# Float32 projections as three fp32r products of high and low parts, with one buffer for q, k and v

## The chip, the cores and the metric

The kernel runs on one core of one Trainium2 chip. The metric is the device time of one execution in microseconds (us), lower is better. Engines are named TensorE (PE; PEld is its weight load), VectorE (DVE), ScalarE (ACT), GpSimd (POOL) and SyncE (SP).

## The reference, cut to what matters

64 recordings of 125 frames with 256 features go through: a convolution of width and stride 2 with a layer norm (63 tokens of 256 features each); a causal attention with 16 heads on the layer-normed tokens, added to the residual; then, on a second layer norm, a block that sums a dense path (attention with residual and norm, gated feed-forward of 1024) and a sparse path (top 2 of 8 experts). The weights of both attentions and of the router are 256 wide, and all products are float32:

```python
h = _L0_tok_ref(x, ...)
h = h + _L0_attn_ref(_layernorm(h), Wq, bq, Wk, bk, Wv, bv, Wo, bo)
h = h + _L0_ffn_ref(_layernorm(h), wq, wk, wv, wo, w1, w2, w3, ..., router_w, ew1, ew2, ew3)
...
q = (x @ wq).reshape(b, s, H, hd)
k = (x @ wk).reshape(b, s, H, hd)
v = (x @ wv).reshape(b, s, H, hd)
...
h = x + rmsnorm(o @ wo, attn_norm_w)
probs = jax.nn.softmax(xt @ router_w, axis=-1)
```

## The kernel before, in words

A recording's 63 tokens fill a slot of 64. Two slots make a tile of 128 rows, four tiles a group of 512 rows (`T` = 4, `GT` = 512), and there are `G` = 8 groups. Features are two chunks of 128 (`C` = 2). The kernel has a first phase, in which the groups pass through convolution, both attentions, router and dense feed-forward, and a second phase (from about 1130 us of the span) with the experts and the final sums, which the change doesn't touch.

The first phase is a software pipeline written out by hand. Each engine runs `half(ga, gb)`: part A of group `ga` (convolution, layer norms, first attention, queries, keys and router logits of the second attention) interleaved with part B of group `gb` (rest of the second attention, routing, dense feed-forward). `pipeline` calls `half(0, None)`, then seven turns of a hardware loop `half(g + 1, g)`, then `half(None, G - 1)`. The order of the calls in `half` is each engine's order; semaphores join the engines. Attention `a` is 0 or 1.

What one turn does, in PE's order (`half` from L906 on): `turn_x` transposes the input (L721); `score` and `values` of attention 1; four tiles of `conv`, between them `turn_p`, `weigh` and `score` of attention 1; `turn_o(1)`, `project_o(1)`; `turn_n(0)`, `queries(0)`, `place_rows`, `keys(0)`, `values(0)`; `turn(hd)`; the scores of attention 0 between eight units of `ups` and `down`; `turn_o(0)` and `project_o(0)` between them; `turn_n(1)`, `down(gb, 7)`, `queries(1)`, `keys(1)`, `route`.

The products in question are made by `project` (L715) as float32 matmuls. Queries and keys: four products each of 128x128 by 128x512 per attention, from `attnw` and the transposed rows `nT`. Values and output: eight products each of 128x128 by 128x256, from `nT` or `oT` and `attnw`. Router: eight products with 8 columns. The products of `ups` (L871 to L873) are each made as three fp32r products already, of high and low parts.

The other engines around it: ACT copies `nT` (`evac_n`, L540), q (`evac_q`, L549), the values of attention 1 (`evac_v`, L559) and `oT` (`evac_o`, L566) out of PSUM, and takes squares of the output product (L588). DVE, in its own order: `scale` (L1124, L1197), `shift` (L1200 and the statistics, L1113 to L1117), `normalise` (L1124), `route_top` (L1236 to L1255), `scaled` (L1182) and the sum `hd` (L1358), `take_places` (L1261 to L1270), `evac_k` (L1156 or L1160), `evac_v` (L1210), low parts of `hd` (L1368), then `before`, `hidden` and `after` in turn, `residual` (L1220) and the next normalisation. POOL makes the powers for the norms (L402, L404), the masked keys (L421), sums, and sends rows to the experts (L431). SP loads x two groups ahead and saves y.

Each attention has its own `qE`, `kT` and `v` buffers. PSUM has eight banks; queries go to banks 6 and 7 for attention 0 and to 0 and 1 for attention 1, keys to 4 and 5, and `nT` comes from banks 0 and 1.

## Time and profile before

| | us |
|---|---|
| median of 3 runs (lowest, highest) | 1404.16 (1400.17, 1404.39) |
| the profiled execution | 1401.67 |
| its span from first to last instruction | 1399.7 |
| PE busy, matmuls | 1178.8 (84%) |
| DVE busy | 734.7 (52%) |
| ACT busy | 449.9 (32%) |
| POOL busy | 388.7 (28%) |

Times in rows are microseconds from the start of the span, then the duration, unless marked otherwise. A count (x16) says that neighbouring records of one form were merged. The end of a matmul is modelled and reaches past the start of the next one, so a pace is read from start to start. A float32 matmul of the program leaves two records, an fp32r one leaves one. In brackets stands how long the engine sat idle before, and whose work ended that. The granted clock is the share of TensorE's full clock: 1.00 is 2.4 GHz and 0.50 is 1.2 GHz.

### The profile page before, as it was taken

What the parts mean: (1) busy time and instruction counts of PE and PEld (TensorE: products, weight loads), DVE (VectorE), ACT (ScalarE), POOL (GpSimd) and SP (SyncE); (2) the same over time, 40 slices, a digit from 0 to 9 for tenths busy, and PEclk for the clock granted to TensorE, in tenths of its full rate; (3) what the DMA queues carried; (4) which work ended last, traced back from release to release, by engine and by line L of the source; (5) the groups of instructions that cost most, each with busy time, mean ns of one, the idle gap of its engine ahead of it and who ended that gap; (6) DMA issues with size and microseconds to landing.
All of it is one profiled execution on the core that took longest, in us unless ns stands there. A gap on an engine that the chain in (4) does not pass through costs nothing.

```text
span 1399.7 us, 23599 instructions
## 1 busy us (share of the span) xinstructions
PE 1178.8 (84%) x7680; PEld 901.7 (64%) x7681; DVE 734.7 (52%) x1782; ACT 449.9 (32%) x947; POOL 388.7 (28%) x428
## 2 busy tenths in 40 slices
PE   0587799989997998999899979989995989999940
PEld 0465667767775776676677757766774867777730
DVE  2342564375347435644753474356445256666647
ACT  0142332333232323323332323233232334444432
POOL 0041140214023220403140232214031633344333
PEclk9787999999999999999999999999996999999985
DMA  5300000100010000000000100000030323333337
GB/s 132 130 2 4 27 28 5 30 18 31 1 46 0 32 16 30 20 12 28 19 31 1 46 0 32 16 1 16 16 126 26 125 73 104 110 109 107 116 136 238
DMA packets 38482, 71.50 MB, mean 51 GB/s; under 512 B 5757, under 2 KB 28160, under 8 KB 36480
## 3 DMA queue, kind: packets, MB, share of 16 engines
q1 hardware_dynamic: 27552, 48.68, 11.1%
q0 software_dynamic: 6672, 17.45, 3.3%
q10 hardware_dynamic: 4176, 4.13, 0.9%
q8 instruction: 70, 1.15, 0.3%
q14 instruction: 12, 0.10, 0.0%
HBM read 43.81 MB, written 27.48 MB: 51 GB/s over the span
## 4 chain that ended last, share of the span: by engine, by line
PE 67%; DVE 13%; issue 7%; ACT 6%; POOL 3%; DMA 2%; SPq 1%; DVEq 0%; ACTq 0%; POOLq 0%
PE ps L715 19%; PE ps L880 6%; PE ps L818 5%; PE ps L801 4%; PE ps L871 4%; PE ps L833 4%; PE ps L873 4%; PE ps L872 4%; PE ps L1041 4%; PE ps L721 3%; DMA x_in<-in_x 2%; PE ps L792 2%; PE ps L1018 2%; PE ps L1020 2%; PE ps L1019 2%
## 5 line engine op out<-in xcount | busy, mean ns | idle before, releaser
L1165 DVE SCALAR_TENSOR_TENSOR gate<-gate,ps 128x512 f32<-128x512 f32 x64 | 44.0, 688 | 180.9 <-ACT gate L574 180.9
L402 POOL TENSOR_TENSOR vare<-mv,epsv 128x4 f32<-128x4 f32 x24 | 4.8, 201 | 475.7 <-DVE mv L1117 475.7
L715 PE MATMUL ps<-nT,attnw 128*128 128x512 f32 x256 | 124.7, 639 | 6.4 <-ACT nT L540 6.4
L535 ACT ACTIVATE pT<-ps 128x512 f32<-128x512 f32 x128 | 76.5, 597 | 166.5 <-PE ps L818 166.5
L880 PE MATMUL ps<-w,xT 128*128 128x256 f32 x512 | 124.0, 385 | 0.4 <-DVE xT L1169 0.4
L421 POOL TENSOR_TENSOR kM<-kT,colv 128x512 f32<-128x512 f32 x64 | 66.0, 1042 | 201.4 <-PE ps L801 92.3
L1136 DVE TENSOR_REDUCE mx<-ps 128x16 f32<-128x1024 f32 x64 | 78.2, 1222 | 72.8 <-PE ps L801 72.8
L871 PE MATMUL ps<-hdT,w 128*128 128x512 f32 x256 | 109.3, 427 | 7.0 <-DVE hdT_low L1368 4.1
L818 PE MATMUL ps<-ident,probs 128*128 128x128 f32 x512 | 83.3, 286 | 30.3 <-ACT pT L535 12.4
L528 ACT ACTIVATE probs<-scores 128x1024 f32<-128x1024 f32 x64 | 67.7, 1057 | 126.3 <-DVE scores L1138 126.3
L880 PEld LDWEIGHTS ps<-w,xT 128*128 128x128 f32 x512 | 94.2, 190 | 14.4 <-DVE xT L1169 0.8
L872 PE MATMUL ps<-hdT_low,w 128*128 128x512 f32 x256 | 101.7, 397 | 0.0
L873 PE MATMUL ps<-hdT,w_low 128*128 128x512 f32 x256 | 101.6, 397 | 0.0
L833 PEld LDWEIGHTS ps<-v,pT 128*64 128x64 f32 x2048 | 70.8, 139 | 36.6 <-issue 19.9
L833 PE MATMUL ps<-v,pT 128*64 128x34 f32 x2048 | 84.1, 228 | 12.0 <-DVE o L1148 8.7
L715 PEld LDWEIGHTS ps<-nT,attnw 128*128 128x128 f32 x256 | 51.1, 205 | 65.8 <-issue 56.1
L818 PEld LDWEIGHTS ps<-ident,probs 128*128 128x128 f32 x512 | 56.5, 142 | 53.1 <-ACT probs L528 17.8
L574 ACT ACTIVATE gate<-ps 128x512 f32<-128x512 f32 x64 | 38.1, 595 | 156.6 <-PE ps L873 156.6
L1041 PE MATMUL ps<-wd,mhidT 128*128 x288 | 79.4, 398 | 10.1 <-ACT mhidT L664 6.3
L502 POOL DMA_INDIRECT back<-z,target x72 | 71.6, 995 | 38.8 <-ACT z L658 19.6
L1138 DVE TENSOR_TENSOR scores<-ps,mx 128x1024 f32<-128x1024 f32 x64 | 78.4, 1224 | 2.8
L801 PEld LDWEIGHTS ps<-kM,qE 64*128 64x128 f32 x1024 | 63.6, 191 | 24.1 <-issue 23.7
(162 smaller groups left out, 2354.8 us busy)
## 6 DMA issues: line engine op xcount, KB each, us to landing
m<-sent SPq DMA_DIRECT2D x72, 130.0 KB, 2.1
zg<-back SPq DMA_DIRECT2D x8, 1024.0 KB, 6.3
x_in<-in_x SPq DMA_DIRECT2D x16, 496.0 KB
wu_whole<-in_ew SPq DMA_DIRECT2D x1, 4096.0 KB, 13.5
my<-y_mid SPq DMA_DIRECT2D x32, 128.0 KB, 2.4
out<-my ACTq DMA_DIRECT2D x16, 252.0 KB
y_mid<-y SPq DMA_DIRECT2D x7, 512.0 KB, 3.0
attnw<-in_attn_w SPq DMA_DIRECT2D x1, 2048.0 KB, 12.9
```

The lines of the kernel that those rows point to most:

```text
L535: act.activation(pT[:, c, :], ps[:, 2, :], ACT.Copy).then_inc(s_pT_a, 1)
L715: mm = pe.matmul(dst, left(c), right(c), start=(c == 0), stop=(c == chunks - 1))
L801: mm = pe.matmul(to, qE[a][rows, c, 2 * j + s, :, :], kM[rows, j % 2, c, s, :, :], start=False, stop=True, skip_group_check=True)
L818: mm = pe.transpose(ps[:, 2, P * x:P * x + P], probs[:, C * RR * u + x, :, :], ident[:])
L833: mm = pe.matmul(ps[SLOT * e:SLOT * e + SLOT, 3, at:at + 2 * VW], pT[:, u, P * x + SLOT * e:P * x + SLOT * e + SLOT], v[a][:, j, head(c, r ...
L871: pe.matmul(to, high, hdT[:, k, :], start=(k == 0), stop=False)
L872: pe.matmul(to, high, hdT_low[:, k, :], start=False, stop=False)
L873: mm = pe.matmul(to, low, hdT[:, k, :], start=False, stop=(k == C - 1))
L880: mm = pe.matmul(ps[:, 6 + j // 2, D * (j % 2):D * (j % 2) + D], hidT[:, i % 4, P * j:P * j + P], w2[:, i, :], start=(i == 0 and j % 2 == ...
L1041: mm = pe.matmul(ps[:, 6 + r, 0:D], mhidT[:, r, c, :], wd[:, bass.ds(e, 1), c, :].rearrange("p e i -> p (e i)"), start=(c == 0), stop=(c = ...
L1136: link("ab"[a], g, dve.tensor_reduce(mx[:, j % 2, :], by_head, AX, ALU.max))
L1138: dve.tensor_tensor(scores[:].rearrange("p x s k -> p (x s) k"), by_head, mx[:, j % 2, :].unsqueeze(2).broadcast_to([P, H, SLOT]), ALU.sub ...
```

## The change

Each weight matrix of the two attentions and the router is kept as a high part, rounded to fp32r, and a low part, the float32 weight less the high part. ACT makes the high parts once, DVE the low parts (`split_attention`), in the first half-turn. The transposed rows `nT` and attention outputs `oT` get low parts too: ACT's copies out of PSUM now round to fp32r, and DVE subtracts them from PSUM (`low_n`, `low_o`, two operations of 512 columns each, for both attentions, in every group). Each float32 product becomes three fp32r products: high by high, high by low weight (`highs`) and low by high weight (`lows`).

Queries and keys become one function. For attention 0 it issues the 16 products that need no low part of `nT`, waits for the low parts, and issues the other 8; for attention 1 it waits first, since the queries overwrite the banks that the low parts are made from. `place_rows` comes after both instead of between them. `project_o` issues its 16 high products, waits for the low parts of `oT`, and issues 8 more. In the last half-turn `place_rows` waits for the low parts of `oT` instead of the copies. The start of the kernel waits for two memsets fewer, because q, k and v have one buffer for both attentions.

```diff
--- before.py
+++ after.py
@@ -89,23 +89,27 @@
-        nT = s1("nT", [P, C, GT])
-        n, qE, kT, v = [], [], [], []
-        for a in range(2):
-
-            nx = s1(f"n{a}", [P, T, SENT if a else D])
-            n.append(nx[:, :, 0:D])
-            qE.append(s1(f"qE{a}", [P, C, 2 * T, 2, SLOT]))
-            kT.append(s1(f"kT{a}", [P, T, C, P]))
-            v.append(s1(f"v{a}", [P, T, H, 2, VW]))
-        attnw = s1("attnw", [P, 8, C, D])
-        router = s1("router", [P, C, E])
+        nT = s1("nT", [P, C, GT], F32R)
+        nT_low = s1("nT_low", [P, C, GT], F32R)
+        n0 = s1("n0", [P, T, D])
+        attnw = s1("attnw", [P, 8, C, D], F32R)
+        nx = s1("n1", [P, T, SENT])
+        n = [n0, nx[:, :, 0:D]]
+        qE = s1("qE", [P, C, 2 * T, 2, SLOT])
+        kT = s1("kT", [P, T, C, P])
+        v = s1("v", [P, T, H, 2, VW])
+        attnw_whole = beneath("attnw_whole", [P, 8, C, D])
+        attnw_low = s1("attnw_low", [P, 8, C, D], F32R)
+        router_whole = beneath("router_whole", [P, C, E])
+        router_low = s1("router_low", [P, C, E], F32R)
+        router = s1("router", [P, C, E], F32R)
+        oT = s1("oT", [P, 2, GT], F32R)
+        oT_low = s1("oT_low", [P, 2, GT], F32R)
...
@@ -304,8 +308,8 @@
-            sp.dma_start(attnw[:], attn_w).then_inc(s_w[2], 16)
-            sp.dma_start(router[:], router_in).then_inc(s_w[2], 16)
+            sp.dma_start(attnw_whole[:], attn_w).then_inc(s_w[2], 16)
+            sp.dma_start(router_whole[:], router_in).then_inc(s_w[2], 16)
...
@@ -556,7 +560,7 @@
-                        act.activation(v[1][rows, 2 * b:2 * b + 2, :, s, 0:HD].rearrange("p j h d -> p (j h) d"),
+                        act.activation(v[rows, 2 * b:2 * b + 2, :, s, 0:HD].rearrange("p j h d -> p (j h) d"),
                                        ps[rows, 2 + b, :].rearrange("p (h d) -> p h d", d=HD), ACT.Copy)\
...
@@ -603,6 +607,12 @@
                             exps(1, gb, j + 1)
                     evac_o(1, gb)
                     squares(gb, 0)
+                if A and not Bh:
+                    act.wait_ge(s_w[2], 32)
+                    for a in range(2):
+                        act.activation(attnw[:, 4 * a:4 * a + 4, :, :], attnw_whole[:, 4 * a:4 * a + 4, :, :], ACT.Copy)\
+                           .then_inc(s_aw_high, 1)
+                    act.activation(router[:], router_whole[:], ACT.Copy).then_inc(s_aw_high, 1)
                 if A:
                     evac_n(0, ga)
                     evac_q(0, ga)
@@ -707,7 +717,19 @@
         @block.tensor
         def _(pe):
             pe.wait_ge(s_w[0], 96)
-            pe.wait_ge(s_setup, 9)
+            pe.wait_ge(s_setup, 7)
+
+            def highs(dst, left, right, right_low, first=True):
+
+                for c in range(C):
+                    pe.matmul(dst, left(c), right(c), start=(first and c == 0), stop=False, skip_group_check=True)
+                    pe.matmul(dst, left(c), right_low(c), start=False, stop=False, skip_group_check=True)
+
+            def lows(dst, left_low, right):
+
+                for c in range(C):
+                    mm = pe.matmul(dst, left_low(c), right(c), start=False, stop=(c == C - 1), skip_group_check=True)
+                return mm
 
             def project(dst, left, right, chunks=C):
 
@@ -746,26 +768,45 @@
                     pe.wait_ge(s_oT_a, g * 4 + 2)
                 turn(n[a], 0, s_nT_ps)
 
-            def queries(a, g):
+            def queries_and_keys(a, g):
                 pe.wait_ge(s_nT_a, g * 4 + 2 * a + 2)
-                if a == 0 and isinstance(g, int):
-                    pe.wait_ge(s_w[2], 32)
-                for c in range(C):
-                    project(ps[:, (0 if a else 6) + c, :], lambda k: attnw[:, 4 * a, k, P * c:P * c + P],
-                            lambda k: nT[:, k, :]).then_inc(s_q_ps, 1)
-
-            def keys(a, g):
-                for c in range(C):
-                    project(ps[:, 4 + c, :], lambda k: attnw[:, 4 * a + 1, k, P * c:P * c + P],
-                            lambda k: nT[:, k, :]).then_inc(s_k_ps, 1)
+                if isinstance(g, int) and g == 0:
+                    pe.wait_ge(s_aw_low, 2 * a + 1)
+
+                def weights(w, i, c):
+                    return lambda k: w[:, 4 * a + i, k, P * c:P * c + P]
+
+                def bank(i, c):
+                    return (4 if i else 0 if a else 6) + c
+
+                late = 0 if a else 1
+                if late == 0:
+                    pe.wait_ge(s_nT_low, g * 4 + 2 * a + 2)
+                for i in range(2):
+                    for c in range(C):
+                        for k in range(C):
+                            pe.matmul(ps[:, bank(i, c), :], weights(attnw, i, c)(k), nT[:, k, :], start=(k == 0), stop=False,
+                                      skip_group_check=True)
+                            pe.matmul(ps[:, bank(i, c), :], weights(attnw_low, i, c)(k), nT[:, k, :], start=False, stop=False,
+                                      skip_group_check=True)
+                        if late == 0:
+                            lows(ps[:, bank(i, c), :], weights(attnw, i, c), lambda k: nT_low[:, k, :])\
+                                .then_inc((s_q_ps, s_k_ps)[i], 1)
+                if late:
+                    pe.wait_ge(s_nT_low, g * 4 + 2 * a + 2)
+                    for i in range(2):
+                        for c in range(C):
+                            lows(ps[:, bank(i, c), :], weights(attnw, i, c), lambda k: nT_low[:, k, :])\
+                                .then_inc((s_q_ps, s_k_ps)[i], 1)
 
             def values(a, g):
                 if a == 0:
                     pe.wait_ge(s_q, g * 4 + 2)
                 for j in range(T):
-                    bank = (2 if a else 6) + j // 2
-                    mm = project(ps[:, bank, D * (j % 2):D * (j % 2) + D], lambda k: nT[:, k, P * j:P * j + P],
-                                 lambda k: attnw[:, 4 * a + 2, k, :])
+                    to = ps[:, (2 if a else 6) + j // 2, D * (j % 2):D * (j % 2) + D]
+                    high, low = (lambda k, t=t: t[:, k, P * j:P * j + P] for t in (nT, nT_low))
+                    highs(to, high, lambda k: attnw[:, 4 * a + 2, k, :], lambda k: attnw_low[:, 4 * a + 2, k, :])
+                    mm = lows(to, low, lambda k: attnw[:, 4 * a + 2, k, :])
                     if j % 2:
                         mm.then_inc(s_v_ps, 1)
 
@@ -844,9 +885,16 @@
 
             def project_o(a, g):
                 pe.wait_ge(s_oT_a, g * 4 + 2 * a + 2)
-                for j in range(T):
-                    mm = project(ps[:, 2 + j // 2, D * (j % 2):D * (j % 2) + D], lambda e: oT[:, e, P * j:P * j + P],
-                                 lambda e: attnw[:, 4 * a + 3, e, :])
+
+                def to(j):
+                    return ps[:, 2 + j // 2, D * (j % 2):D * (j % 2) + D]
+
+                for j in range(T):
+                    highs(to(j), lambda e: oT[:, e, P * j:P * j + P], lambda e: attnw[:, 4 * a + 3, e, :],
+                          lambda e: attnw_low[:, 4 * a + 3, e, :], first=(j % 2 == 0))
+                pe.wait_ge(s_oT_low, g * 4 + 2 * a + 2)
+                for j in range(T):
+                    mm = lows(to(j), lambda e: oT_low[:, e, P * j:P * j + P], lambda e: attnw[:, 4 * a + 3, e, :])
                     if j % 2:
                         mm.then_inc(s_wo, 1)
 
@@ -884,9 +932,13 @@
 
             def route(g):
 
-                for j in range(T):
-                    mm = project(ps[:, 4, E * j:E * j + E], lambda k: nT[:, k, P * j:P * j + P],
-                                 lambda k: router[:, k, :])
+                if isinstance(g, int):
+                    pe.wait_ge(s_aw_low, 3)
+                for j in range(T):
+                    to = ps[:, 4, E * j:E * j + E]
+                    high, low = (lambda k, t=t: t[:, k, P * j:P * j + P] for t in (nT, nT_low))
+                    highs(to, high, lambda k: router[:, k, :], lambda k: router_low[:, k, :])
+                    mm = lows(to, low, lambda k: router[:, k, :])
                 mm.then_inc(s_lg_ps, 1)
 
             def place_rows(g):
@@ -929,17 +981,16 @@
                     turn_o(1, gb)
                 if not A:
 
-                    pe.wait_ge(s_oT_a, gb * 4 + 4)
+                    pe.wait_ge(s_oT_low, gb * 4 + 4)
                     place_rows(gb)
                 if Bh:
                     project_o(1, gb)
                 if A:
                     turn_n(0, ga)
-                    queries(0, ga)
+                    queries_and_keys(0, ga)
                 if A and Bh:
                     place_rows(gb)
                 if A:
-                    keys(0, ga)
                     values(0, ga)
                 if Bh:
                     pe.wait_ge(s_hd, gb + 1)
@@ -986,8 +1037,7 @@
                 if Bh:
                     down(gb, 7)
                 if A:
-                    queries(1, ga)
-                    keys(1, ga)
+                    queries_and_keys(1, ga)
                     pe.wait_ge(s_k, ga * 4 + 3)
                     route(ga)
 
             dve.memset(chosen[:], 0.0).then_inc(s_setup, 1)
-            dve.memset(v[0][0:SLOT], 0.0).then_inc(s_setup, 1)
-            dve.memset(v[0][SLOT:P], 0.0).then_inc(s_setup, 1)
-            dve.memset(v[1][0:SLOT], 0.0).then_inc(s_setup, 1)
-            dve.memset(v[1][SLOT:P], 0.0).then_inc(s_setup, 1)
-            dve.wait_ge(s_setup, 5)
-            for a in range(2):
-                for s in range(2):
+            dve.memset(v[SLOT:P], 0.0).then_inc(s_setup, 1)
+            dve.wait_ge(s_setup, 3)
+            for s in range(2):
+                ins = dve.memset(v[SLOT * s:SLOT * s + SLOT, :, :, s, HD:VW], 1.0)
             ins.then_inc(s_setup, 1)
...
@@ -1200,6 +1247,30 @@
                 link("a", g, dve.tensor_tensor(h0[:], h0[:], rowv[:, BETA:BETA + 1, :].broadcast_to([P, T, D]), ALU.add))
                 statistics(g, h0)
 
+            def split_attention(a):
+                dve.wait_ge(s_aw_high, a + 1)
+                part = slice(4 * a, 4 * a + 4)
+                dve.tensor_tensor(attnw_low[:, part, :, :], attnw_whole[:, part, :, :], attnw[:, part, :, :].bitcast(F32),
+                                  ALU.subtract).then_inc(s_aw_low, 1)
+                if a:
+                    dve.wait_ge(s_aw_high, 3)
+                    dve.tensor_tensor(router_low[:], router_whole[:], router[:].bitcast(F32), ALU.subtract)\
+                       .then_inc(s_aw_low, 1)
+
+            def low_n(a, g):
+                for c in range(C):
+                    dve.wait_ge(s_nT_a, g * 4 + 2 * a + c + 1)
+                    dve.tensor_tensor(nT_low[:, c, :], ps[:, c, :], nT[:, c, :].bitcast(F32), ALU.subtract)\
+                       .then_inc(s_nT_low, 1)
+
+            def low_o(a, g):
+                for b in range(2):
+                    dve.wait_ge(s_oT_a, g * 4 + 2 * a + b + 1)
+                    high, low = (t[:, :, 2 * P * b:2 * P * (b + 1)].rearrange("p e (t q) -> p t e q", q=SLOT)
+                                 for t in (oT, oT_low))
+                    dve.tensor_tensor(low, ps[:, b, :].rearrange("p (t e q) -> p t e q", e=2, q=SLOT), high.bitcast(F32),
+                                      ALU.subtract).then_inc(s_oT_low, 1)
+
             def evac_v(g):
                 for b in range(2):
                     dve.wait_ge(s_v_ps, g * 4 + b + 1)
@@ -1343,10 +1414,18 @@
                         route_top(gb)
                 if A:
                     scale(ga)
+                if Bh:
+                    low_o(1, gb)
+                if A:
                     shift(ga)
+                if A and not Bh:
+                    split_attention(0)
+                if A:
                     normalise(ga, 1, h0, n[0])
                 if A and Bh:
                     route_top(gb)
+                if A:
+                    low_n(0, ga)
                 if not A:
 
                     take_places(gb)
@@ -1362,6 +1441,8 @@
                     evac_k(0, ga)
                 if A:
                     evac_v(ga)
+                if A and not Bh:
+                    split_attention(1)
                 if Bh:
                     for c in range(C):
                         dve.wait_ge(s_hdT_a, gb * 2 + c + 1)
@@ -1384,6 +1465,7 @@
                 if Bh:
                     hidden(gb, 5)
                 if A:
+                    low_o(0, ga)
                     residual(ga)
                 if Bh:
                     hidden(gb, 6)
@@ -1396,6 +1478,9 @@
                     normalise(ga, 2, h, n[1])
                 if Bh:
                     hidden(gb, 7)
+                if A:
+                    low_n(1, ga)
+                if Bh:
                     scaled(gb, 1, 6, W_FF)
                 if A:
```

## Rows read from the trace of the kernel before

**Rows 1.** The page's first line.

```profile
span 1399.7 us, 23599 instructions
```

**Rows 2.** Chain that ended last (start us, us, engine, line): four turns' queries.

```profile
176.52 5.53 PE ps L715 x8
...
306.75 3.70 PE ps L715 x8
...
821.97 5.36 PE ps L715 x8
...
951.91 3.70 PE ps L715 x8
```

**Rows 3.** Timeline, one turn (start us, us, engine, line, operation, out<-in, count, [idle]).

```profile
555.69 1.37 DVE L1124 TENSOR_SCALAR h<-h,mv,rstd 128x256 f32<-128x256 f32 x4
...
557.10 1.23 DVE L1197 TENSOR_TENSOR h<-h,rowv 128x1024 f32<-128x1024 f32 x1
...
558.48 5.70 PE L715 MATMUL ps<-attnw,oT 128*128 128x256 f32 x16 [0.69 <-ACT oT L566]
...
562.84 1.38 DVE L1124 TENSOR_SCALAR n<-h,mv,rstd 128x256 f32<-128x256 f32 x4 [1.40 <-POOL rstd L404]
...
564.28 1.09 PE L721 MATMUL ps<-ident,n 128*128 128x128 f32 x8
...
569.65 0.31 PE L897 MATMUL ps<-chosen,before_t 128*128 128x40 f32 x2
...
570.86 0.19 DVE L1261 TENSOR_TENSOR place<-ps,filled 128x32 f32<-128x32 f32 x1 [0.30 <-PE ps L901]
...
572.68 0.75 DVE L1156 TENSOR_SCALAR kT<-ps,colv 128x512 f32<-128x512 f32 x1 [0.77 <-PE ps L715]
...
574.20 3.62 PE L715 MATMUL ps<-attnw,nT 128*128 128x256 f32 x16
...
576.12 1.41 DVE L1210 TENSOR_TENSOR v<-ps,rowv 64x512 f32<-64x512 f32 x2 [0.97 <-PE ps L715]
...
579.29 1.29 DVE L1368 TENSOR_TENSOR hdT_low<-ps,hdT 128x512 fp32r<-128x512 f32 x2
...
580.63 0.50 PE L871 MATMUL ps<-hdT,w 128*128 128x512 f32 x1 [0.39 <-DVE hdT_low L1368]
```

**Rows 4.** Timeline of another turn, from the transposes of n.

```profile
433.38 1.97 PE L721 MATMUL ps<-ident,n 128*128 128x128 f32 x8 [2.90 <-DVE n L1124]
...
436.03 5.48 PE L715 MATMUL ps<-nT,attnw 128*128 128x512 f32 x8 [0.69 <-ACT nT L540]
...
452.33 0.50 PE L871 MATMUL ps<-hdT,w 128*128 128x512 f32 x1 [0.38 <-DVE hdT_low L1368]
```

**Rows 5.** Stretch of that turn: engines' busy time, clock, DMA share, GB/s.

```profile
432.90:439.60 6.70, 5.54 (x12) 3.07 (x13) 6.38 (x20) 1.20 (x2) 0.46 (x1) 0.50 0.01 2
```

**Rows 6.** Timeline of PE: fp32r products, float32 products, router, fp32r again.

```profile
596.46 0.40 PE L872 MATMUL ps<-hdT_low,w 128*128 128x512 f32 x1
...
598.79 0.39 PE L873 MATMUL ps<-hdT,w_low 128*128 128x512 f32 x1
...
639.73 7.03 PE L715 MATMUL ps<-nT,attnw 128*128 128x512 f32 x16
...
646.60 1.85 PE L715 MATMUL ps<-router,nT 128*128 128x8 f32 x16
...
1085.62 0.63 PE L872 MATMUL ps<-hdT_low,w 128*128 128x512 f32 x1
...
1087.75 0.60 PE L871 MATMUL ps<-hdT,w 128*128 128x512 f32 x1
```

**Rows 7.** Timeline of PE at the start of two turns.

```profile
521.52 3.62 PE L721 MATMUL ps<-ident,x_in 128*128 128x128 f32 x16 [1.38 <-DVE lg L1230]
...
532.96 0.63 PE L818 MATMUL ps<-ident,probs 128*128 128x128 f32 x4 [0.88 <-ACT v L559]
...
649.82 1.96 PE L721 MATMUL ps<-ident,x_in 128*128 128x128 f32 x16 [1.37 <-DVE lg L1230]
```

23 lines of the change are left out of this document (11 added, 12 removed).

## Prediction

> **What bounds the kernel now.** I read the page first: one span of 1399.7 us [rows 1], in a run that took 1401.67 us; the runs shown have a median of 1404.16, so the profiled execution is 0.2% below it and the sum is made against 1401.67. A difference of about 0.3% (4.2 us) is the least that a measurement of this kernel can tell from no change.
>
> Then the chain of waits in order of time, for its repeats. The loop runs seven times, at 129 us a turn (306.75 to 951.91 is five), and the chain passes twice per turn through the products that change, but not equally: four of the seven turns have the queries of the first attention at 3.70 us, three at some 5.4 us [rows 2]. The timeline of one turn of each kind shows why. I call the 3.70 kind E: the output product of the second attention, `project_o(1)`, runs slowly there (5.70 us for 16 records, against 3.62 for 16 records of the same shape later, the values), it ends as the normalised rows `n` are ready, and TensorE (PE) hardly idles before `turn_n(0)` [rows 3]. In the other kind, L, PE sits idle 2.90 us for VectorE (DVE), and then transposes and queries are slow: 1.97 against 1.09 us, 5.48 against 3.70 [rows 2 to 4]. The granted clock says why: 0.50, that is 1.2 of 2.4 GHz, over 432.9 to 439.6 [rows 5]. PE idled, or did little, before the clock fell; it came back some way into dense work.
>
> From `scale` to the first `ups` (555.69 to 580.63, 24.9 us) the order is: DVE scales, shifts, takes statistics and normalises; PE transposes `n`; queries, placing, keys, values; DVE moves out places, keys, values and low parts of `hd`; `ups` [rows 3]. DVE and PE hand over to each other with little slack. That stretch and the end of each turn (output product, queries, keys, router [rows 6]) decide; at the turn's start the values lie beside other work: PE's next step waits for ScalarE's copy of them [rows 7].
>
> **The change part by part.**
>
> *Prices on PE.* A float32 product of 512 columns is two records; 16 take 6.87 us from start to start (639.73 to 646.60), 0.859 per product. An fp32r product of 512 columns goes at 0.233 (596.46 to 598.79, ten steps), so three cost 0.70; at the low clock 0.426 (1085.62 to 1087.75, five steps) [rows 6]. Queries and keys are 24 of them: 5.6 us against 6.87. With 256 columns no fp32r product is in the trace. From below it can't beat a weight load with 8 columns behind it, 0.116 (the router's 16 records in 1.85 us); from above, the same load and half of 0.233 one after the other, 0.233 [rows 6]. I take 0.125, near the lower end, since at 512 columns most of the load is plainly hidden. Eight products of values or output are then 24 x 0.125 = 3.0 us instead of 3.45 (the values' 3.62 [rows 3] less the 0.16 by which a group's modelled end reaches past the next start, as 7.03 against 6.87 [rows 6]). The router becomes 24 records at 0.116, 2.77 instead of 1.85: +0.92 [rows 6].
>
> The Trainium skill, page "TensorE: Matmul & The Clock Gate", Part 3, "The mechanism", says that a weight load overlaps running matmuls only when it goes to other row groups, and its section "LDWEIGHTS" would make one of 128 columns 107 ns; by the two, as an estimate, 24 products of 256 columns would take 5.1 us, more than float32 takes. The fp32r products here all use every row group, and 0.233 at 512 columns has no room for that load behind a stream of 213 ns (the page's rate): the trace speaks against the rule, though not at 256 columns.
>
> *Low parts on DVE.* A pair of 512-column subtractions from PSUM costs 1.29 (the `hdT_low` row) [rows 3]. Per turn there are four pairs:
> - `low_o(1)` stands between scale and shift, that is, on the chain to `n`: +1.29, bare.
> - `low_n(0)` comes behind `route_top`; the 16 high products (3.7 us) cover it: 0.
> - `low_o(0)` runs beside the 16 high products of `project_o(0)` (2.0 us): 0; without that cover 1.29.
> - `low_n(1)`: its queries wait for both parts, with `down(gb, 7)` between turn and queries as cover: +0.15, between 0 and 1.29.
>
> *The stretch from scale to ups, kind E.* `n` is finished 1.29 later and `turn_n(0)` starts at 565.6 instead of 564.28. `project_o(1)` still runs at the low clock: 16 high products at 0.226 (a load at that clock: 16 x-transposes in 3.62 [rows 7]) and 8 low ones end near 563.3, so PE now idles 2.3 us where it idled almost none. Kind L idled 2.90 and had the low clock after it, and at the x-transposes 1.38 stands before it [rows 4, 7]. So I expect kind E to lose it here as well: transposes to queries then take 2.65 (433.38 to 436.03 [rows 4]), and queries start at 568.2. What does the low clock cost in dense work? In E's `project_o` 16 records take 2.1 us more than at full speed (5.70 against 3.62), in L's queries 8 records take 1.8 more (5.48 against 3.70) [rows 2 to 4]. I take 1.8 for the 24 products here (ends: 0, and 4.6, all 24 at 0.426): 7.4 us, so they end at 575.6; keys ended at 574.20 before.
>
> *What is moved.* `place_rows` now follows the keys instead of the queries, and DVE's `take_places` stands ahead of `evac_k` and `evac_v` in its queue: all of them wait. After 575.6: placing 1.2 (569.65 to 570.86), places 1.05 (570.86 to 572.68 less the idle 0.77), two key copies 1.5, two pairs of value copies 2.85, low parts of `hd` 1.29: 583.5, against 580.63: **+2.9** [rows 3]. Values also wait for ScalarE's copies of q; I take it that they are ready before DVE gets to them: 0. GpSimd's sends wait for the places but stand in its queue behind the key masks of the last tile, which wait for scores issued after `ups` has begun, so they lose nothing; SP issues the same transfers at the same points.
>
> *Kind L.* `turn_n(0)` at 434.67, queries at 437.32, keys' end 444.7, `ups` at 452.65 against 452.33: **+0.3** [rows 4].
>
> *End of the turn.* Output product -0.45, queries and keys -1.27, router +0.92, `low_n(1)` +0.15: **-0.65**.
>
> *Start of the turn.* Values 0.45 sooner: nothing, by [rows 7]. The x-transposes take 3.62 or 1.96 as the clock stands [rows 7]; which turns get which may change, by 1.7 each way and turn, and that is in the range.
>
> *Once.* Splitting the weights on DVE is two operations of 2048 columns, 2.46 each (twice the 1.23 for 1024 [rows 3]). The first hides 1.4 of it behind GpSimd's `rstd`, as before each normalisation [rows 3]: +1.05; the second, ahead of the first scores: +2.45; the faster products of the first half-turn -0.7, about one turn's end. Bounds 0 and 4.9. ScalarE's high copies come before `n` is there, if the weights have landed. In the last half-turn `place_rows` waits for the second `low_o` part: +0.7. Two memsets less, during the first load of x: 0. One buffer for q, k and v adds no wait: PE has passed each buffer's last reader before the next attention's products are issued.
>
> Sum: 4 x 2.9 + 3 x 0.3 - 7 x 0.65 + 2.8 + 0.7 = +11.5, so 1413 us.
>
> **The rivals.**
> - *The clock returns early.* The queries lose 0.6 instead of 1.8: 7 x 1.2 = 8.4 less, 1405. For it: queries follow the transposes closely. Against: both rows with dense work at the low clock lost about 2.
> - *The clock stays up* (other side: faster). The place is the idle before `turn_n(0)`; if that doesn't cost the clock, 1.8 us of low-clock loss and 0.9 of slow transposes go in every turn: 7 x 2.7 = 19 less, 1394. It decides if the granted clock is 1.00 there. For it: E's turns now keep it. Against: 2.3 us and more of idling, where elsewhere 1.38 stood before the low clock.
> - *Loads don't hide at 256 columns.* At 0.233, 24 products take 5.6: output and values each lose up to 2.6 per turn against my 3.0, the values about 2 of it behind DVE: 7 x 4.6 = 32 more, 1445. That is what the page's rule above would do here, in this trace's prices. Against it: the full-clock 512-column pace.
>
> **How the numbers follow.** Forecast 0.55 (its own range 1408 to 1419), early return 0.20, clock up 0.15, loads bare 0.10. Slower by over 0.3%: nearly all of the first, all of the last: 0.64. Within: most of the second: 0.19. Faster: the third and a little: 0.17. The range leaves out the last case and the far end of the third: 1396 to 1424; its top takes in half of the bound with all products at the low clock.
>
> **What would show it.** In the changed profile: `shift` 1.29 later behind `low_o`; `turn_n(0)` waiting over 2 us for DVE in all seven turns, clock 0.50 in transposes and queries; queries and keys 7.4 us there but 5.6 at the turn's end; 256-column fp32r at 0.12 to 0.13; `place` waited for by DVE. It is wrong if the clock stays at 1.00 after `turn_n(0)`, or if values take over 3.5 us.

## The result and the profile after

The changed kernel takes 1429.88 us (median of 4 runs, 1428.72 to 1432.63) against 1402.16 for the kernel before beside it (median of 4, 1394.24 to 1404.39): a ratio of 1.023, 95% interval [1.019, 1.027]. The ratios here are the record's, with their intervals, and not quotients of the two medians, which here give 1.020. The changed kernel is slower, as forecast, but by 27.7 us instead of 11.5, and outside the range. The profiled execution has a span of 1427.1 us, against 1399.7 [rows 1]; the two spans differ by 27.4 us, and the account below is made of them.

Starts of named rows cut each turn into stages: the transposes of x, `scale`, `turn_n(0)`, the first `ups`, `turn_n(1)`, and the next transposes of x. The table gives means over the loop's seven turns (six for `turn_n(1)` to the next x-transposes), from the two timelines. The forecast column adds up the prediction's terms for the same stretch.

| stage | before, us | after, us | whole run | forecast |
|---|---|---|---|---|
| start of the span to the loop's first x-transposes | 132.79 | 138.03 | +5.2 | +2.8 |
| x-transposes to `scale` | 33.65 | 34.64 | +7.0 | 0 |
| `scale` to `turn_n(0)` | 8.59 | 9.89 | +9.1 | +9.0 |
| `turn_n(0)` to `ups` | 17.46 | 18.33 | +6.1 | +3.5 |
| `ups` to `turn_n(1)` | 56.49 | 55.88 | -4.3 | -3.2 |
| `turn_n(1)` to the next x-transposes | 12.80 | 13.05 | +1.5 | -1.2 |
| last `turn_n(1)` to the end of the span | 376.83 | 379.65 | +2.8 | +0.5 |
| sum | | | +27.4 | +11.5 |

The timeline of one turn, to be read against [rows 3], has these lines:

```profile
567.11 1.37 DVE L1171 TENSOR_SCALAR h<-h,mv,rstd 128x256 f32<-128x256 f32 x4
...
568.51 1.22 DVE L1244 TENSOR_TENSOR h<-h,rowv 128x1024 f32<-128x1024 f32 x1
...
569.30 0.28 PE L726 MATMUL ps<-attnw_low,oT 128*128 128x256 f32 x1
...
569.87 1.29 DVE L1271 TENSOR_TENSOR oT_low<-ps,oT 128x512 fp32r<-128x512 f32 x2
...
570.95 0.28 PE L726 MATMUL ps<-attnw_low,oT 128*128 128x256 f32 x1
571.08 1.22 DVE L1247 TENSOR_TENSOR h<-h,rowv 128x1024 f32<-128x1024 f32 x1
...
576.99 1.97 PE L743 MATMUL ps<-ident,n 128*128 128x128 f32 x8 [4.57 <-DVE n L1171]
...
579.64 0.79 PE L788 MATMUL ps<-nT,attnw 128*128 128x512 f32 x1 [0.69 <-ACT nT L544]
...
586.05 1.99 PE L731 MATMUL ps<-nT_low,attnw 128*128 128x512 f32 x8
...
587.88 0.31 PE L949 MATMUL ps<-chosen,before_t 128*128 128x40 f32 x2
...
589.09 0.19 DVE L1332 TENSOR_TENSOR place<-ps,filled 128x32 f32<-128x32 f32 x1 [4.63 <-PE ps L953]
...
589.55 0.38 PE L725 MATMUL ps<-attnw,nT 128*128 128x256 f32 x1 [0.50 <-ACT qE L553]
...
591.37 2.84 DVE L1281 TENSOR_TENSOR v<-ps,rowv 64x512 f32<-64x512 f32 x4
...
592.47 1.03 PE L743 MATMUL ps<-ident,hd 128*128 128x128 f32 x8
...
594.24 1.29 DVE L1449 TENSOR_TENSOR hdT_low<-ps,hdT 128x512 fp32r<-128x512 f32 x2
...
595.58 0.50 PE L919 MATMUL ps<-hdT,w 128*128 128x512 f32 x1 [0.52 <-DVE hdT_low L1449]
```

The low parts `oT_low` stand between the two additions that were back to back, so `n` is 1.29 later. From 569.30 to 570.95 are 14 steps of fp32r products of 256 columns, a pace of 0.118, so the output product is over early and PE idles 4.57 us before the transposes. These take 1.97, at the low clock, where the turn of [rows 3] had 1.09. The 24 products of queries and keys take 8.24 (579.64 to 587.88). The places wait for PE, the values for ScalarE's copies of q, and `ups` for the low parts of `hd`. From the places to the low parts of `hd` DVE has no idle time, so the values' wait of 0.50 delays nothing.

The granted clock, in stretches of the same turn (busy time of PE, PEld, DVE, ACT and POOL, then clock, DMA share, GB/s):

```profile
577.00:581.00 4.00, 3.31 (x11) 2.71 (x12) 3.73 (x15) 1.19 (x2) 0.00 (x0) 0.50 0.00 0
581.00:585.00 4.00, 4.00 (x11) 3.04 (x10) 3.43 (x7) 0.00 (x0) 0.00 (x0) 0.50 0.00 0
585.00:589.00 4.00, 4.00 (x23) 3.41 (x21) 0.00 (x0) 2.29 (x4) 0.00 (x0) 0.96 0.00 0
```

Before, the same part of the turn that [rows 3] are from (564.2 to 572.2) had a clock of 1.00. Four of the seven turns look like this now, with 4.57 us of idling; in the other three PE idles some 2.1 to 2.3, and they lose the clock in the transposes as well.

The start of the next turn, to be read against [rows 7]:

```profile
662.19 0.36 PE L731 MATMUL ps<-router,nT_low 128*128 128x8 f32 x2
...
662.82 0.19 DVE L1301 TENSOR_TENSOR lg<-ps,rs 128x32 f32<-128x32 f32 x1
...
664.73 3.67 PE L743 MATMUL ps<-ident,x_in 128*128 128x128 f32 x16 [2.18 <-issue]
...
668.05 1.20 PE L833 MATMUL ps<-maskr,identr 128*128 128x512 f32 x2
...
669.19 1.85 PE L842 MATMUL ps<-kM,qE 64*128 64x128 f32 x16
```

The transposes of x take 3.67, and the mask and score products after them are still slow. PE idled 2.18 before them, and the profile names no work that ended it ("issue"); the logits were there at 663.01. In the kernel before this gap was 1.37 to 1.65 in six turns, now it is 1.80 to 2.18; in the first turn of the loop it is 0.70 in both. Two of the seven turns had the transposes at 1.96; now all seven take 3.29 to 3.67.

The first half-turn, DVE and POOL:

```profile
61.00 2.26 DVE L1253 TENSOR_TENSOR attnw_low<-attnw_whole,attnw 128x2048 fp32r<-128x2048 f32 x1
61.16 2.15 POOL L406 TENSOR_TENSOR vare<-mv,epsv 128x4 f32<-128x4 f32 x1 [5.87 <-DVE mv L1164]
...
82.64 2.29 DVE L1253 TENSOR_TENSOR attnw_low<-attnw_whole,attnw 128x2048 fp32r<-128x2048 f32 x1
...
82.77 4.05 POOL L425 TENSOR_TENSOR kM<-kT,colv 128x512 f32<-128x512 f32 x2 [0.77 <-PE ps L842]
...
84.85 1.01 DVE L1257 TENSOR_TENSOR router_low<-router_whole,router 128x16 fp32r<-128x16 f32 x1
...
88.29 3.05 DVE L1455 COPY filled<-marks 128x8 f32<-128x8 f32 x1
```

The splits take 2.26 and 2.29, but they also stretch what runs beside them. A sum of four elements per row on POOL (`vare`) takes 2.15, and a copy of eight on DVE (`filled`) 3.05 beside POOL's large subtraction, where the kernel before has 0.20 and 0.48 for them. Two key masks take 4.05 from start to end of the pair. One caution on the first row of the table: the stretch to the loop's first x-transposes isn't the same in every profile of the same code. It is 132.79 and 132.74 in two runs with the first half-turn of before, and 126.70 in a third, 2.9 of the difference ahead of the first `scale`.

### The profile page after: what moved, and what is told of

Read it like the earlier page. It is cut to its first block, busy times and chain, and to the rows that moved or that the text cites. A ratio compares the mean times of both kernels' runs of the same rounds, so it can differ in the third digit from the quotient of the medians.

```text
span 1427.1 us, 24584 instructions
## 1 busy us (share of the span) xinstructions
PE 1167.3 (82%) x8128; PEld 949.2 (67%) x8129; DVE 775.5 (54%) x1845; ACT 452.0 (32%) x950; POOL 392.1 (27%) x428
## 4 chain that ended last, share of the span: by engine, by line
PE 63%; DVE 16%; issue 8%; ACT 6%; POOL 3%; DMA 2%; SPq 1%; DVEq 0%; ACTq 0%; POOLq 0%
PE ps L928 6%; PE ps L859 5%; PE ps L842 4%; PE ps L919 4%; PE ps L874 4%; PE ps L743 4%; PE ps L921 4%; PE ps L920 4%; PE ps L1091 4%; PE ps L737 3%; PE ps L788 3%; PE ps L731 3%; PE ps L790 3%; DMA x_in<-in_x 2%; PE ps L833 2%
## 5 line engine op out<-in xcount | busy, mean ns | idle before, releaser
L842 PE MATMUL ps<-kM,qE 64*128 64x128 f32 x1024 | 77.8, 294 | 0.0
L1091 PEld LDWEIGHTS ps<-wd,mhidT 128*128 128x128 f32 x288 | 50.1, 189 | 37.3 <-issue 32.0
```

The lines of the kernel that those rows point to most:

```text
L842: mm = pe.matmul(to, qE[rows, c, 2 * j + s, :, :], kM[rows, j % 2, c, s, :, :], start=False, stop=True, skip_group_check=True)
L1091: mm = pe.matmul(ps[:, 6 + r, 0:D], mhidT[:, r, c, :], wd[:, bass.ds(e, 1), c, :].rearrange("p e i -> p (e i)"), start=(c == 0), stop=(c = ...
```

## Experiments

The theory after the result had three parts: the bare 1.29 us costs more than itself, because it takes the granted clock in every turn; the start of a turn pays because of what the router does ahead of it; and the splits of the first half-turn cost more than their own time. Each run is given with its edit against the changed kernel, unless another is named; the stages are those of the table.

**Low parts of the output behind the shift.**

```diff
                 if A:
                     scale(ga)
-                if Bh:
-                    low_o(1, gb)
-                if A:
                     shift(ga)
+                if Bh:
+                    low_o(1, gb)
```

> Only DVE's order changes: the low parts of the second attention's output are made behind shift and its statistics, where DVE waits some 1.4 us for GpSimd's rstd, and not ahead of shift. Theory order (the subtraction stands bare on the chain to n): scale to turn_n(0) falls from 9.88 to about 8.6 us in each of the seven turns, the project_o low products come some 2.5 us later and fill part of PE's idle time, 9 us in all or more if the clock then stays up: 1415 to 1421. Theory clock (what counts is only how long PE idles there): the idle time shrinks by 1.3 us and if that is too little for the clock, the same 9 us. Theory end of turn (router and loop end): under 2 us, 1428 to 1430.

Measured: 1405.33 (median of 10, 1394.99 to 1413.86), ratio 1.0052 [1.0017, 1.0086]. `scale` to `turn_n(0)` is 8.59 again, and `turn_n(0)` to `ups` is 15.2 instead of 18.33. Its timeline:

```profile
561.30 1.26 DVE L1271 TENSOR_TENSOR oT_low<-ps,oT 128x512 fp32r<-128x512 f32 x2
...
562.61 1.21 PE L731 MATMUL ps<-attnw,oT_low 128*128 128x256 f32 x8 [0.40 <-DVE oT_low L1271]
...
564.23 1.10 PE L743 MATMUL ps<-ident,n 128*128 128x128 f32 x8 [0.40 <-DVE n L1171]
...
566.06 0.50 PE L788 MATMUL ps<-nT,attnw 128*128 128x512 f32 x1 [0.74 <-ACT nT L544]
```

and its clock over the queries and keys:

```profile
564.20:568.20 4.00, 3.24 (x17) 2.64 (x18) 3.73 (x14) 1.81 (x7) 1.26 (x2) 1.00 0.00 0
568.20:572.20 4.00, 4.00 (x22) 3.31 (x21) 3.48 (x7) 1.65 (x3) 0.00 (x0) 1.00 0.00 0
```

The low products now end just ahead of `n`, PE waits 0.40, and the clock is 1.00 through transposes, queries and keys. So two operations worth 1.29 us in their place cost 4.4 us a turn in this profile, that of the fastest of the ten runs; in the medians it is 24.55 us, 3.5 a turn. The start of a turn is 34.31 on the mean here, with none of the seven turns at 32.5.

**The same load in the kernel before.** The other way round: two unread subtractions of 512 columns on DVE between `scale` and `shift`, and nothing else of the change. This is extra work that no result uses. Edit against the kernel before:

```diff
                 if A:
                     scale(ga)
+                if A and Bh:
+                    for b in range(2):
+                        dve.wait_ge(s_oT_a, gb * 4 + 2 + b + 1)
+                        dve.tensor_tensor(hdT_low[:, b, :], ps[:, b, :], nT[:, b, :], ALU.subtract)
+                if A:
                     shift(ga)
```

> The kernel before with float32 products, and on DVE alone two subtractions of 512 columns between scale and shift in each of the seven turns, in the place and size of low_o(1) (their result is not read). Theory clock: bare they are 1.29 us a turn, 9 us, but the longer idle time of PE ahead of turn_n(0) takes the clock too in the turns that kept it, so from turn_n(0) to ups goes from 16.4 to about 19 in those: 16 to 20 us more than before in all. Theory order: 9 us more, and 16.4 stays where it was.

Measured: 1420.31 (1414.23 to 1426.63), ratio 1.0131 [1.0086, 1.0176]. `scale` to `turn_n(0)` is 9.88; `turn_n(0)` to `ups` is 19.4 to 20.1 in five turns and 16.36 in two. One of the five, with the clock:

```profile
568.03 1.97 PE L721 MATMUL ps<-ident,n 128*128 128x128 f32 x8 [4.19 <-DVE n L1124]
...
570.68 6.59 PE L715 MATMUL ps<-nT,attnw 128*128 128x512 f32 x8 [0.69 <-ACT nT L540]
```

```profile
568.00:572.00 4.00, 3.29 (x10) 2.37 (x11) 3.73 (x15) 1.19 (x2) 0.01 (x1) 0.50 0.01 4
572.00:576.00 4.00, 4.00 (x6) 1.42 (x6) 2.27 (x4) 1.45 (x2) 0.00 (x0) 0.50 0.00 0
```

PE idles 4.19 and then works at 0.50; in the two turns that stay at 16.36 it idles 1.30. The load alone, without one fp32r product, brings over half of the loss.

**Work for PE in the idle time.** Twelve fp32r products of 512 columns, whose results no one reads, between `project_o(1)` and `turn_n(0)`:

```diff
                     project_o(1, gb)
+                if A and Bh:
+                    for f in range(12):
+                        pe.matmul(ps[:, f % 2, :], identr[:], maskr[:], start=True, stop=True, skip_group_check=True)
                 if A:
                     turn_n(0, ga)
```

> Twelve fp32r products of 512 columns that nothing reads (2.8 us at full clock) stand on PE between project_o(1) and turn_n(0), in banks that the transposes then overwrite. Theory clock: the granted clock is 1.00 in the transposes and the queries, so 0.9 us of slow transposes and 1.3 to 2.4 us of slow queries go: 2.2 to 3.3 us a turn, 15 to 23 us less, 1407 to 1415. Theory order (DVE's chain sets the stretch and the clock little): within 3 us of 1430. If the fillers run at the low clock in the turns where project_o does, they end late and cost up to 3 us there.

Measured: 1415.10 (1414.20 to 1418.57), ratio 1.0129 [1.0073, 1.0186]. `turn_n(0)` to `ups` is 15.1 in three turns, 16.5 in two and 18.0 in two; `scale` to `turn_n(0)` stays at 9.88 to 10.32. Against the changed kernel (1429.88) the added work made it some 15 us faster: it was PE's idling ahead of the transposes that cost the clock. Where it stays at 18.0, the extra products did not keep it.

**The router's low parts left out.** One high by high product per chunk, 8 records instead of 24; the low parts of the router product are left out.

```diff
-                    highs(to, high, lambda k: router[:, k, :], lambda k: router_low[:, k, :])
-                    mm = lows(to, low, lambda k: router[:, k, :])
+                    for k in range(C):
+                        mm = pe.matmul(to, high(k), router[:, k, :], start=(k == 0), stop=(k == C - 1), skip_group_check=True)
```

> The router is left with its high by high product alone (8 records of 8 columns instead of 24; the two products with low parts are left out). Theory end of turn: 1.8 us less of PE per turn (16 x 0.113), and the clock at the next turn's start recovers one step sooner in the turns where it is low through the first scores, another 1.1 us: up to 2.9 us a turn, 13 to 20 us less, 1410 to 1417. Theory order or clock at turn_n(0): only PE's 1.8 us, of which the wait for the key copies hides about half a microsecond: 9 to 12 us less, 1418 to 1421, and from x-transposes to scale stays at 34.6 us.

Measured: 1412.14 (1410.90 to 1414.58), ratio 1.0101 [1.0045, 1.0157]. Start of a turn 34.11 on the mean and 32.5 in one turn only, end of a turn 12.2, loop's first x-transposes at 134.96. The products themselves are 16 x 0.113 = 1.8 us per turn, but the end of the turn gains 0.9: in six turns the gap ahead of the x-transposes grows to 2.7 to 3.1, so it does not follow the logits, and these turns stay slow. The turn at 32.5 is the loop's first, where the gap is 0.70 in every profile with the router last. Between the changed kernel and this run only the length of the router differs there. The x-transposes of that turn in the kernel before, in the changed kernel, and in this run behind its router:

```profile
132.79 1.97 PE L721 MATMUL ps<-ident,x_in 128*128 128x128 f32 x16 [0.70 <-DVE lg L1230]
```

```profile
138.03 3.57 PE L743 MATMUL ps<-ident,x_in 128*128 128x128 f32 x16 [0.70 <-DVE lg L1301]
```

```profile
133.31 0.95 PE L941 MATMUL ps<-router,nT 128*128 128x8 f32 x8
...
134.96 1.96 PE L743 MATMUL ps<-ident,x_in 128*128 128x128 f32 x16 [0.70 <-DVE lg L1301]
```

Over these transposes the clock is 1.00, 0.52 and 1.00. All nine profiles with the router last agree: 3.34 to 3.57 behind 24 records (five), 1.96 or 1.97 behind 16 float32 records (three) or 8 (this one). In the first turn it is the longer run of short products that costs the clock; in the other six this run did not tell the router's share from the gap's.

**The router between queries and keys.** Same products, other place: in attention 1 the router goes to bank 3 after the queries, and DVE takes its maximum ahead of the key copies. First together with the first edit (low parts behind the shift):

```diff
+                    if late == 0 and i == 0:
+                        route(g)
...
-                    pe.wait_ge(s_k, ga * 4 + 3)
-                    route(ga)
...
-                    evac_k(1, ga)
                     route_max(ga)
+                    evac_k(1, ga)
```

> The kernel with low_o behind shift, and the router's products moved between queries and keys of the second attention (in bank 3), so that a turn of PE's loop ends in dense products of 512 columns. Theory loop end (the gap ahead of the x-transposes is set by when PE's instructions of the next turn have been fetched, and short products at the end shorten the lead): the x-transposes start within 0.3 us of the last lg or key copy instead of 1.3 to 1.7, and the clock is up for them in more turns: 0.8 to 2 us a turn below the kernel with low_o behind shift, 1390 to 1400. Rival (the gap is a fixed price of the loop): within its spread, 1395 to 1414, with the gap as it was.

Measured: 1394.20 (1391.37 to 1395.88), ratio 0.9941 [0.992, 0.9963], so faster than the kernel before. Start of a turn 32.49 in all seven turns, `turn_n(0)` to `ups` 15.2 to 16.0, end of a turn 13.59. The x-transposes wait 0.86 for the second key copy and start 0.1 after its end, as the theory of this run had it, so the longer gap is not a fixed price of the loop; that instruction fetching sets it was not shown. Then by itself:

> The changed kernel with only the router's products moved between queries and keys of the second attention, low parts of the output where the change put them. Theory: the start of each turn costs 1.0 us more because 24 router records of 8 columns come last before the x-transposes, so that these begin at the low clock in all turns and stay there longer; with queries or keys last they run at full clock: 32.5 us from x-transposes to scale in all turns, as in the run with both moves, and 2.1 less per turn, while turn_n(0) to ups stays near 18 and the scale to turn_n(0) at 9.88: some 1415. Rival: what the start of the turn costs comes from the phase that the earlier clock loss sets; then without the other move it stays at 34 to 35 in most turns and the time at 1425 or more.

Measured: 1418.53 (1418.00 to 1420.76), ratio 1.0134 [1.0092, 1.0177]. Start of a turn 32.49 in all seven turns, 9.88 as in the changed kernel, `turn_n(0)` to `ups` 17.9 in all seven (three in the changed kernel, the other four 18.6 to 18.7), end 13.58. The end of one turn, and the clock from its key products to its x-transposes:

```profile
655.24 0.63 PE L790 MATMUL ps<-nT,attnw_low 128*128 128x512 f32 x1
...
658.07 0.62 PE L731 MATMUL ps<-nT_low,attnw 128*128 128x512 f32 x2
...
659.55 1.96 PE L743 MATMUL ps<-ident,x_in 128*128 128x128 f32 x16 [0.86 <-DVE kT L1209]
```

```profile
650.00:653.90 3.90, 3.90 (x31) 3.61 (x29) 1.66 (x4) 2.87 (x6) 1.62 (x3) 1.00 0.00 0
653.90:658.30 4.40, 4.40 (x16) 3.49 (x15) 1.07 (x3) 0.23 (x1) 1.95 (x1) 0.61 0.31 105
658.30:661.50 3.20, 2.34 (x19) 1.96 (x18) 1.38 (x2) 0.99 (x2) 1.92 (x2) 1.00 0.09 29
```

The clock still falls behind the router's short products (0.61 from 653.90), but now it falls in dense key products, and is back at the x-transposes, which take 1.96 with a gap of 0.86. The twelve key products take 4.4 us (from 654.11) instead of 2.8 (657.03 to 659.82 in the changed kernel), but the end of the turn is only 0.5 longer, since the gap is shorter. The low clock at the start of the turn is thus a matter of what stands last in the turn: with the router moved it is gone, whether the clock is lost at `turn_n(0)` (here) or not (the run with both edits). The move changes two things at once, dense products last and a shorter gap; but for the first turn, no run parts them.

**Places between high and low products.** `place_rows` after the 16 high products of attention 0's queries and keys, ahead of the 8 low ones.

```diff
                 if late:
                     pe.wait_ge(s_nT_low, g * 4 + 2 * a + 2)
+                    if between:
+                        between()
...
-                    queries_and_keys(0, ga)
-                if A and Bh:
-                    place_rows(gb)
+                    queries_and_keys(0, ga, (lambda: place_rows(gb)) if Bh else None)
```

> The changed kernel with place_rows issued between the 16 high and the 8 low products of the first attention's queries and keys, no longer behind all of them. Theory order: DVE's take_places then comes some 2 us sooner and is done before the keys are, so from turn_n(0) to ups falls from 18.3 to about 17.0 a turn: 7 to 10 us less, 1420 to 1423. Theory clock: the queries and keys stay at the low clock and the value copies wait for the last of them; at most 0.5 us a turn, 1426 to 1430.

Measured: 1438.60 (1436.78 to 1439.56), ratio 1.026 [1.0224, 1.0297]: a miss, and slower. `turn_n(0)` to `ups` grows to 18.9 to 19.5. The timeline, with `turn_n(0)` at 578.75:

```profile
588.67 2.09 PE L731 MATMUL ps<-nT_low,attnw 128*128 128x512 f32 x8
...
589.42 2.79 ACT L553 ACTIVATE qE<-ps,qbias,qscale 128x512 f32<-128x512 f32 x4 [8.07 <-PE ps L731]
...
592.26 0.38 PE L725 MATMUL ps<-attnw,nT 128*128 128x256 f32 x1 [1.50 <-ACT qE L553]
```

The last low products of q come behind the places, so ScalarE's four copies of q start 10.67 us after `turn_n(0)` instead of 9.72, and the values wait for them, 13.51 after `turn_n(0)` instead of 12.56. The places come 2 us sooner, to no use: DVE now waits 2.22 for the values ahead of its value copies, where in the changed kernel it waited 4.63 for the places and then not at all. With the places early the copies of q set the end.

**Weight splits where DVE waits.** The first split behind the normalisation, the second and the router's behind the low parts of n.

```diff
                 if A and not Bh:
-                    split_attention(0)
-                if A:
                     normalise(ga, 1, h0, n[0])
+                if A and not Bh:
+                    split_attention(0)
...
                     low_n(0, ga)
+                if A and not Bh:
+                    split_attention(1)
...
                     evac_v(ga)
-                if A and not Bh:
-                    split_attention(1)
```

> The changed kernel with both weight splits of the first half-turn moved in VectorE's order: the first behind the normalisation, the second and the router's behind the low parts of n, where VectorE then waits 6.92 us for the keys and GpSimd is idle for 13 us. Theory: the prologue's +5.24 us (first x-transposes of the loop at 138.03 against 132.79) is those splits, bare on VectorE and slowing GpSimd's key masks (2.04 for two became 4.05) and being slowed by its large subtraction (the copy of marks 0.48 became 3.05). Then that start comes down to 133 to 134, nothing else in a turn changes, and the time is some 4.5 us lower, about 1425. Rival: it is the products at the low clock and the longer way to the first scores; then the start stays above 136.5 and the time above 1428.

Measured: 1420.73 (1418.96 to 1421.55), ratio 1.0144 [1.0101, 1.0186], a larger gain than expected. The loop's first x-transposes are at 131.15, the turns as in the changed kernel.

```profile
61.13 0.20 POOL L406 TENSOR_TENSOR vare<-mv,epsv 128x4 f32<-128x4 f32 x1 [5.87 <-DVE mv L1164]
...
67.16 2.28 DVE L1253 TENSOR_TENSOR attnw_low<-attnw_whole,attnw 128x2048 fp32r<-128x2048 f32 x1
...
69.35 0.17 DVE L1257 TENSOR_TENSOR router_low<-router_whole,router 128x16 fp32r<-128x16 f32 x1
...
80.17 1.04 POOL L425 TENSOR_TENSOR kM<-kT,colv 128x512 f32<-128x512 f32 x1 [0.76 <-PE ps L842]
...
82.53 0.52 DVE L1455 COPY filled<-marks 128x8 f32<-128x8 f32 x1
```

`vare` is 0.20 again, the router's split 0.17 instead of 1.01, a key mask 1.04, `filled` 0.52. Where the change put them, the splits cost 6.9 us more than here (138.03 less 131.15): 2.0 ahead of `turn_n(0)` (10.56 and 8.60 from the first `scale`) and 5.1 from there to `turn_n(1)` (57.58 and 52.49). These two stretches come out alike in the six other profiles with both splits where the change put them (10.6, and 57.9 to 58.4), so the variation named above does not make this gain.

**One buffer alone**, in the kernel before:

```diff
...
-            qE.append(s1(f"qE{a}", [P, C, 2 * T, 2, SLOT]))
-            kT.append(s1(f"kT{a}", [P, T, C, P]))
-            v.append(s1(f"v{a}", [P, T, H, 2, VW]))
...
+        qE = [s1("qE", [P, C, 2 * T, 2, SLOT])] * 2
+        kT = [s1("kT", [P, T, C, P])] * 2
+        v = [s1("v", [P, T, H, 2, VW])] * 2
...
```

> The kernel before with one buffer for q, k and v alone (float32 products as they were, two memsets fewer). All theories: no change, within 3 us of the kernel before. If the shared buffer made waits of its own, the turns would be longer with the clock and the order of before.

Measured: 1399.16 (1394.98 to 1407.07), ratio 0.9994 [0.9961, 1.0027]. It costs nothing that can be measured.

**Two combinations.** The low parts behind the shift and the router early, with the places between and the second split behind the second scores of the first half-turn:

> All four: low_o behind shift, router between queries and keys, place_rows between high and low products, and the second split of the weights behind the second scores of the first half-turn. By the theories together: turns of 123 to 126 us and 3 us less ahead of them, 1380 to 1395, below both kernels. If the stretch is bound elsewhere once the clock is up, place_rows brings nothing and the time is that of the router kernel less 2 us.

Measured: 1394.89 (1391.89 to 1400.53), ratio 0.9945 [0.9925, 0.9966], the same as without the last two. The split didn't become cheaper there: the loop's first x-transposes are at 141.02, against 138.26 with the first two moves alone. The end of a turn is 12.03 in all but one turn, with the clock at 1.00 over the keys; `turn_n(0)` to `ups` is 16.2 to 17.0. Why the clock stays up there is open.

Low parts behind the shift, router early, splits where DVE waits:

> The run with low parts of the output behind shift and the router between queries and keys, and with both weight splits moved as in the run of the splits alone. Theory: the three add up: prologue 133 to 134, 32.5, 8.6 and 15.2 to 16 us in the turn's stages, so 1389 to 1390, a ratio of 0.990 to 0.992 to before. Rival: an earlier start changes the clock's phase and gives some of it back: 1393 or more.

Measured: 1388.53 (7 runs, 1386.74 to 1391.44), ratio 0.9915 [0.9884, 0.9946]. The stages are 131.98 to the first x-transposes, then 32.49, 8.6 to 8.85, 15.2 to 16.0, 55.88 and 13.60. One by one the three moves took 24.55, 11.35 and 9.15 us off the median of the changed kernel, 45.05 in sum, and together 41.35. That is more than the whole loss: with the same products the kernel is 0.85% faster than before in this order, and 2.3% slower in the order of the change.

## Why the prediction was right in direction and wrong in size

- **Prices on PE: right.** Of 256 columns the pace is 0.118 (taken 0.125), the 24 values take 2.92 (589.55 to 592.47; forecast 3.0), the router's records 0.113, queries and keys at the end of a turn 5.7 (5.6). The Trainium skill's rule on weight loads (page "TensorE: Matmul & The Clock Gate", Part 3, "The mechanism") would, by the prediction's estimate, have made the values 5.1; the measurement decides against it for these products.
- **`low_o(1)` bare: right**, +1.29 in every turn, and so was its consequence, a wait of over 2 us ahead of `turn_n(0)` and the low clock behind it in all turns. The runs with the load taken away, put into the kernel before, and covered by other work on PE show that cause. The rivals that the clock stays up, or returns early, fell.
- **The low clock's price: too small.** It was taken as 1.8 us in the queries and keys, 7.4 in all. Three turns have 7.5 to 8.0; four have 8.2 to 8.4, since the clock stays low for half of the 24 products. These are the turns in which the output product runs at full clock and ends early, and PE idles 4.57 instead of the 2.3 that I worked out from an output product at the low clock. (The prediction's 563.3 for its end is not the sum of the terms beside it, as 24 products at 0.226 would end at 563.9; the three turns that had it at the low clock idle 2.13 to 2.34.) The three come out as forecast from `turn_n(0)` to `ups`, at 17.9; the four, 0.7 longer, make the difference between +6.1 and +3.5.
- **What is moved: right.** From the end of the keys to `ups` are 7.7 us (587.88 to 595.58) against 7.9. The values' wait for ScalarE's copies of q, put at 0, costs nothing in this order, as DVE comes to them without idling; it has little room, as the run with the places between shows.
- **The start of the turn: the step that failed most.** It said 0, and that a change of turns, 1.7 each, was in the range. It cost 7.0 us: none of the seven turns has its x-transposes at full clock now (two had, and losing them is 3.3 us), and four, at 35.0 to 35.3, are longer than any before, with the low clock reaching on into the scores in the one shown. I looked at what the values do there, and priced the longer router product at its own +0.92, with nothing for what it and the gap behind it do to the clock. Moving the router shows that what stands last in the turn is the cause: 32.49 in every turn. The loop's first turn, with the same gap of 0.70 in all, shows the longer router product as the cause there (3.57 behind 24 records, 1.97 behind 16); in the other turns its share and the gap's are not parted. The four turns at 35.0 to 35.3 are the same four in which PE then idles 4.57; why these four isn't shown.
- **The end of the turn: the sign missed.** Forecast -1.2, measured +1.5. The gap ahead of the x-transposes, 1.5 on the mean before and 2.0 after, ate the gain that queries and keys brought; what ends it isn't settled.
- **Once: mis-sized.** The splits were forecast at +3.5 for the first half-turn and are +6.9 by the run that moves them. I counted their own time, not what runs beside them. What the faster products give there (-0.7 forecast) is smaller than the stretch varies.
- **The end of the span: +2.8 against +0.5.** To its `ups` the last half-turn is 0.84 longer (0.7 less 0.2 forecast). The rest, 2.0 us behind it (316.71 against 314.72), is within what that stretch varies: it is 315.39 and 317.32 in two other profiles in which it is the code of before.
- **One buffer: right at 0.** *The output product* gave 0.61 per turn, 0.45 forecast.

The range failed because its top allowed only half of one bound, while five terms missed on the same side: the start of the turn by 7.0, the end of the turn by 2.7, `turn_n(0)` to `ups` by 2.6, the first half-turn by 2.4 and the last stretch by 2.3. The 0.3% that the prediction took as the least that can be told from no change is also too small for this kernel: runs of the kernel before lie between 1390.41 and 1409.03.

## What to carry to other kernels

A short load on a chain that already makes PE wait is priced by what the wait does to the granted clock, in every turn that still had it, and not by its own time alone: 1.29 us cost 3.5 to 4.4. Look for what stands last ahead of a gap that every turn has: here, dense products in place of products of a few columns, with the shorter gap that came with them, gave 11.35 us. New once-only work belongs where its engine and its neighbour both wait (9.15 us here), and its price is read from the rows of both engines.

## What the runs showed of the hardware

- A sum of four elements per row on POOL took 2.15 us beside DVE's split of two SBUF operands, and 0.20 without it, and a key mask 1.04 alone, but two of them 4.05 beside the other split. The Trainium skill says in "GPSIMD Engine Reference", "1. Specifications", that the two engines share their SBUF interfaces and that DVE instructions with two SBUF inputs contend; the rows here agree, and show that the small operation pays nearly the whole length of the large one.
- Weight loads of 128 columns are hidden behind fp32r products of 256 columns as well as of 512: 0.118 and 0.233 per product at a clock of 1.00.
- The same x-transposes, with the same 0.70 of idling ahead of them, ran at 0.52 behind 24 products of 8 columns (2.7 us of them) and at 1.00 behind 16 or 8 (1.9 and 0.9 us).
- More work on PE made the kernel faster by some 15 us (the run with unread products), because the engine idled less ahead of the transposes (0.00 to 1.82 us instead of 2.13 to 4.57).
